# Slot attention: the order of passes and waits in the output projection

### Which function is being tuned?

```python
# B=8 sequences, T=128, D=256, H=16 heads, DV=128
o = jnp.einsum('bhtj,bhjd->bhtd', W2, v).transpose(0, 2, 1, 3)
g = (hs @ Wg.T).reshape(B, T, H, DV)
o_n = o * jax.lax.rsqrt(jnp.mean(o * o, axis=-1, keepdims=True) + EPS) * g_norm_weight
o_g = o_n * (g * jax.nn.sigmoid(g))
return o_g.reshape(B, T, H * DV) @ Wo.T      # the output projection
```

### What does the change do?

The passes are in the outer loop and the two sequences in the inner one. The bank is opened by the first matmul of the first sequence alone and closed by the last of the second. Ahead of the passes the kernel waits for the low part of head 0 only; it waits for the high part of head 1 ahead of pass 3, and for its low part ahead of pass 5. Wait values count two tiles in a step (`hold`).

```diff
                         def project_out(j):
-                            hold(pe, out_lo, p, 2, c - 2, 1)
+                            hold(pe, out_lo, p, 2, c - 2, 0)
...
-                            for b in range(2):
-                                t0 = (2 * j + b) * S
-                                passes = [(o, w, e) for e in range(2) for o, w in ((ogT_hi, w_hi), (ogT_hi, w_lo), (ogT_lo, w_hi))]
-                                for i, (o, w, e) in enumerate(passes):
-                                    last = pe.matmul(sum_bank(proj, j)[:, b * 256:(b + 1) * 256], o[e][:, t0:t0 + S], wo(w)[:, e, :],
-                                                     start=(i == 0), stop=(i == len(passes) - 1))
+                            passes = [(o, w, e) for e in range(2) for o, w in ((ogT_hi, wo(w_hi)), (ogT_hi, wo(w_lo)), (ogT_lo, wo(w_hi)))]
+                            for i, (o, w, e) in enumerate(passes):
+                                if i == 3:
+                                    hold(pe, out_hi, p, 2, c - 2, 1)
+                                if i == 5:
+                                    hold(pe, out_lo, p, 2, c - 2, 1)
+                                for b in range(2):
+                                    t0 = (2 * j + b) * S
+                                    last = pe.matmul(sum_bank(proj, j)[:, b * 256:(b + 1) * 256], o[e][:, t0:t0 + S], w[:, e, :],
+                                                     start=(i == 0 and b == 0), stop=(i == len(passes) - 1 and b == 1))
                             last.then_inc(summed, 1)
```

### What did one profiled run look like?

How to read it: one execution, slowest core, us unless ns; L and a number is a source line. 1 busy time by engine, 2 the same in 40 slices (tenths; PEclk the granted TensorE clock), 3 DMA queues, 4 the chain that set the end, 5 groups by cost and what they waited for, 6 DMA issues and landing times. The chain is left out here.

```text
span 935.9 us, 16709 instructions
## 1 busy us (share of the span) xinstructions
PE 848.9 (91%) x5435; PEld 700.6 (75%) x5438; DVE 708.9 (76%) x1182; ACT 576.1 (62%) x1388; POOL 520.4 (56%) x433
## 2 busy tenths in 40 slices
PE   4899999999997787899999999999999955999798
PEld 3788988898896565678888888888888744454587
DVE  6878777786886896788888888888888844778633
ACT  5666657757664465477777777777777733555422
POOL 3677667667755103376666676767676635555200
PEclk9999999999998999999999999999999965999899
DMA  9210011011000001001010101010100003000001
GB/s 288 83 46 17 29 45 45 0 45 45 0 13 1 0 1 57 1 9 50 0 56 0 56 0 56 0 56 0 56 0 13 1 0 99 1 0 2 0 1 46
DMA packets 9270, 28.45 MB, mean 30 GB/s; under 512 B 1521, under 2 KB 6193, under 8 KB 7057
## 3 DMA queue, kind: packets, MB, share of 16 engines
q1 hardware_dynamic: 9232, 27.97, 8.8%
HBM read 26.92 MB, written 1.05 MB: 30 GB/s over the span
## 5 line engine op out<-in xcount | busy, mean ns | idle before, releaser
L155 PE MATMUL bank<-xT_hi,a_w_hi 128*128 128x512 f32 x256 | 112.8, 441 | 4.5 <-POOL a_w_lo L415 4.5
L155 PE MATMUL bank<-xT_lo,a_w_hi 128*128 128x512 f32 x256 | 102.8, 402 | 0.0
L155 PE MATMUL bank<-xT_hi,a_w_lo 128*128 128x512 f32 x256 | 102.7, 401 | 0.0
L155 PE MATMUL bank<-a_w_hi,xT_hi 128*128 128x256 f32 (+1 forms) x256 | 92.7, 362 | 2.1 <-DVE a_qT L1360 1.0
L1166 POOL TENSOR_TENSOR a_swapped<-a_swapped,rope 128x512 f32<-128x512 f32 x64 | 88.9, 1411 | 10.3 <-ACT a_swapped L1239 10.3
L422 POOL TENSOR_TENSOR a_swapped<-a_swapped,rope 128x512 f32<-128x512 f32 x32 | 49.0, 1533 | 68.8 <-ACT a_swapped L527 68.8
L155 PE MATMUL bank<-a_w_hi,xT_lo 128*128 128x256 f32 (+1 forms) x256 | 86.5, 338 | 0.0
L155 PE MATMUL bank<-a_w_lo,xT_hi 128*128 128x256 f32 (+1 forms) x256 | 86.4, 337 | 0.0
L116 POOL TENSOR_TENSOR ln_rstd<-ln_var_eps,ln_power 128x4 f32<-128x4 f32 x12 | 12.1, 1010 | 90.8 <-DVE ln_var_eps L110 90.7
L155 PEld LDWEIGHTS bank<-xT_hi,a_w_hi 128*128 128x128 f32 x256 | 49.3, 193 | 16.0 <-POOL a_w_lo L415 4.9
L526 ACT ACTIVATE a_swapped<-bank 32x512 f32<-32x512 f32 x32 | 18.9, 590 | 68.3 <-PE bank L155 63.3
(11 more groups left out here) (245 smaller groups left out, 2814.7 us busy)
## 6 DMA issues: line engine op xcount, KB each, us to landing
a_w_raw<-in_w SPq DMA_DIRECT2D x8, 1280.0 KB, 5.5
a_w_raw<-in_w SPq DMA_DIRECT2D x7, 1024.0 KB, 4.8
x_ffn_w<-in_ffn_w SPq DMA_DIRECT2D x2, 1024.0 KB, 9.6
x<-in_x SPq DMA_DIRECT2D x2, 512.0 KB, 5.8
a_w_raw<-in_w SPq DMA_DIRECT2D x2, 512.0 KB, 8.0
ctx<-in_ctx SPq DMA_DIRECT2D x1, 1024.0 KB, 16.7
out<-x SPq DMA_DIRECT2D x4, 256.0 KB, 2.2
f_gate_int<-in_ffn_gate SPq DMA_DIRECT2D x1, 704.0 KB, 5.3
```

The lines of the kernel that those rows point to most:

```text
L155: last = pe.matmul(out, w, x, start=(kts[0] == 0 and i == 0), stop=(kts[-1] == KT - 1 and i == len(passes) - 1))
```

### How fast was the old version?

| what | value |
|---|---|
| median of three runs | 936.97 us (930.75 to 938.29) |
| the profiled execution, its time | 938.09 us |
| the profiled execution, its span | 935.9 us |
| TensorE (PE) busy | 848.9 us, 91% |
| its weight loads (PEld) | 700.6 us, 75% |
| VectorE (DVE) busy | 708.9 us, 76% |
| ScalarE (ACT) busy | 576.1 us, 62% |
| GpSimd (POOL) busy | 520.4 us, 56% |
| steps with an output projection | 415 us to 782 us of the span |

### Did it help?

About level: a run takes 0.31% less time than it did.

The changed kernel takes 933.38 us (median of 22 runs, 929.99 to 935.31) against 936.57 us for the kernel before (22 runs): a ratio of 0.9969, 95% interval 0.9956 to 0.9982, so 3 us faster, between 1.7 and 4.1 us. The profiled execution has a span of 930.4 us (before 935.9 us); of these 5.5 us, 1.8 lie ahead of the first step with an output projection (its start is at 401.75 us, before at 403.57), where nothing was changed, and whether that is scatter no run tells.

The account below looks back on a forecast made before the run. TensorE was taken to set the pace in slot attention. Steady steps give 4.8 us, with the draining steps about 7 us, less 2 us for added waits: 5 us off 936.97, so 932 us, range 925 to 940 us.

Parts of the forecast that it names:

- 4.8 us from fourteen steady steps: Slot-attention steady steps: seven c=0 steps keep 0.25 us each and seven c=1 steps 0.44 us each, 4.8 us together.
- when the projection can start: Output projection in steady steps: TensorE could begin about 0.7 us (c=0) and 0.44 us (c=1) earlier.
- the wait for the weights' low part: c=0 steps: TensorE will wait at project_vg for GpSimd's w_lo instead, leaving about 0.25 us of the 0.7 us.
- In a c=1 step no such wait follows, so I keep 0.44 us: c=1 steady steps: no wait for w_lo follows the projection, so the whole 0.44 us is kept, in seven steps.
- 0.25 us in c=0 steps from an earlier residual: c=0 steady steps: a VectorE residual that comes earlier releases mix, keeping about 0.25 us in each of seven steps.
- 1.2 us for each draining step: Two draining steps: of their waits for ogT_lo, 3.0 us and about 1.7 us, 1.2 us each comes back.
- 2 us for 64 added waits: Two more waits in each half, amid 256-column passes: 0.03 to 0.04 us each, 2 us lost together.

### Why was the prediction right in its number and wrong in where the time comes from?

The prediction was 932 us, faster within 1%; the measurement is 933.4 us, 3 us faster than before. The sum was 4.8 us from fourteen steady steps, 2.4 us from the two draining steps, less 2 us for the added waits. Measured in the traces they are 0, 3.7 and 0. (A step begins with `slot_scores` on TensorE. A steady step projects a further half of the sequences, c=0 or c=1, while it finishes an earlier one; the two draining steps at the end have nothing more to project. In a step TensorE does the output projection in two parts, `project_out(0)` and `project_out(1)`, whose results VectorE adds to `x` in `residual(0)` and `residual(1)`, then `project_vg(0)` and `mix(0)`.)

**The main cause.** The changed kernel is faster because of its two draining steps, where TensorE had waited 1.65 and 2.97 us for the low parts: with the new order kept in these two steps alone the kernel took 932.8 us (ratio 0.9964), the whole gain, and its stretch from the last `slot_scores` to the next stage fell from 61.9 to 58.4 us. With the new order in the steady steps alone that stretch stayed at 61.9 us and the step lengths at 24.1 and 24.75 us.

**Right: when the projection can start.** It was said that TensorE could begin 0.7 us earlier in c=0 steps and 0.44 us in c=1 steps, with the second low part landed by the time it is read. It begins 0.73 and 0.42 us earlier (10.06 against 10.79 us, 10.19 against 10.61 us into the step), and no wait is seen ahead of the last passes.

**Right: the wait for the weights' low part.** In c=0 steps TensorE now stands 0.52 us at `project_vg(0)` for GpSimd's split of the weights (the subtraction that gives their low part), as was said. With the wait for VectorE's `residual(0)` at `project_out(1)`, 0.24 us, which was not said, the whole lead is gone there: `project_vg(0)` starts 15.13 us into the step, against 15.16 us before.

**Wrong: "In a c=1 step no such wait follows, so I keep 0.44 us", and 0.25 us in c=0 steps from an earlier residual.** Nothing was kept: thirteen steps take 318.07 us before and 318.08 us after. What was missed stands on VectorE. In a c=1 step TensorE is 0.52 us ahead behind the first `project_out` (11.69 against 12.21 us into the step). The second waits for VectorE's `residual(0)`, and the lead is 0.26 us (13.05 against 13.31 us); `mix(0)` waits for `residual(1)`, and the rest is gone. Ahead of `residual(1)` VectorE does `add_sine(0)`, an addition that reads two tensors from SBUF, while GpSimd splits weights. It ends 0.54 us after that split, whether it began 14.02 us into the c=1 step or, with the change, at 13.49 us; the split ends at 14.31 and 14.32 us. So its duration grew from 0.84 to 1.37 us (in c=0 steps from 1.40 to 2.19 us) and the residual that `mix(0)` waits for came no earlier: `mix(0)` is at 16.21 us of the step, against 16.22 us. In c=0 steps too `residual(1)` came no earlier (16.08 us into the step, against 16.10). The Trainium skill, in "SBUF — State Buffer", under "Who interferes with whom", states that a VectorE instruction with two SBUF inputs and a GpSimd instruction that reads SBUF contend for a shared port, and that it is an exclusive lock. The traces agree: the addition ends 0.54 or 0.55 us after GpSimd's instruction in all four lines read (two kinds of step, before and after), however early it began. The hold-up doesn't show as a wait in the profile but as a longer instruction: VectorE's busy time rose by 7.7 us.

That GpSimd's split decides what the steady steps keep was shown by leaving out half of it for two of the four parts of the weights: the changed kernel then took 923.8 us, with steps of 23.75 (c=1) and 23.65 us (c=0) instead of 24.04 and 24.74 us, and the kernel before took 942.2 us with steps of 24.76 and 24.90 us. With the split at its full length the earlier projection is worth nothing in a steady step; with the shorter split it is worth about 1.0 us in a c=1 step and 1.25 us in a c=0 step, since VectorE then reaches its operation before GpSimd takes the next one, and without the change just after. The 0.29 us by which the c=1 step of the changed kernel fell is what TensorE had stood at `mix(0)` (0.28 us: 0.51 us between two starts in place of 0.23). In a c=0 step the cut also ends TensorE's own wait for the split, and the two can't be told apart. That the way from the split to `mix(0)` goes through the hold-up of this one addition is read from the traces and not shown by a run alone: with the addition moved behind `residual(1)` in the changed kernel it took 0.78 us in a c=1 step, `mix(0)` came 0.17 us earlier, and the step still took 24.09 us (the kernel 933.3 us). What takes the time back there stays open.

**Wrong in size: 1.2 us for each draining step.** The second gave 1.2 us; the first gave 2.46 us. Its projection started 1.54 us earlier, and 0.92 us came from the clock: both kernels do the first projection at the low level (granted clock 0.50, that is 1.2 GHz), in 2.86 us each. Before, with 1.65 us without a matmul just ahead of it, the second projection still ran at 0.69 on average and took 2.08 us; after, without that idle time, the clock was back at 1.00 (2.4 GHz) by then, and it took 1.53 us; `out_of_slots` between them, from its start to the second projection's, fell from 2.01 to 1.64 us.

**Wrong: 2 us for 64 added waits.** The twelve passes with the added waits among them take 1.50 us up to the next matmul, against 1.60 us without: a wait that is already met costs nothing that these rows show. The 0.08 us by which the next matmul starts late behind the passes (0.20 in place of 0.12 us), read as the price of three waits, are there with the new order too.

So the number held by luck, because two errors partly cancelled: 2.8 us net from the steady steps that didn't come, and 1.3 us more from the drain.

### What carries over to other kernels?

Time that one engine wins inside a loop counts only if every engine on the way to the loop's next meeting point arrives sooner. So follow the chain behind the wait through each engine, and look for instructions whose duration differs from place to place (0.68, 0.84, 1.40 us for one shape): here they were held up while they ran, and an earlier start made them longer and did not end them earlier. In the drain, with no further half to project, the earlier starts of 1.54 and 1.23 us counted in full, and 0.92 us more came where TensorE's clock was back sooner.

### What did the runs show of the hardware that was not expected?

A shorter instruction on one engine made a kernel slower: with GpSimd's split cut from 1.29 to 0.75 us in a c=1 step (in a c=0 step from 2.39 to 1.27 us) the kernel before went from 937.0 to 942.2 us, because GpSimd reached its next operation some 0.3 us ahead of VectorE, and VectorE's 0.68 us addition then took 1.57 us. Likewise, moving that addition behind the residual in the kernel before cost 8 us (944.0 us): it took 1.71 us there, behind another GpSimd operation. In these runs which of the two begins first, by tenths of a microsecond, decided over the length of the steps.
